# A perceiver block on 8 cores: small operations in TensorE's waits, decay and swap tiles made on chip, head parities interleaved, a new load plan, and the output on two queues

## The chip, the cores and the metric

One Trainium2 chip; the program runs on all 8 of its cores. The time is the device time in microseconds (us) of the slowest core, from one launch. Each core computes one half (64 tokens) of one of the four batches, but reads all 128 tokens of its batch where attention needs them. No core waits for another.

## What is computed

For each of 4 batches with 128 tokens and width E = 1024, three residual layers in a row:

```python
x = x + xattn(layernorm(x), mask, ctx, ctx)   # Q = h Wq + bq; K, V: the last 128 of the 2048 context
                                              # rows are replaced by h Wk + bk, h Wv + bv;
                                              # softmax(Q K^T / 32 + mask) V
x = x + attn(layernorm(x))                    # 16 heads of 64, rotary q and k, scores * r[h] ** (i - j) for i >= j,
                                              # no softmax; then RMS norm with rms_w, then Wo
x = x + ffn(layernorm(x))                     # BitNet: 8-bit quantised activations, ternary weights;
                                              # silu(x Wg) * (x Wu), RMS norm with ln_weight, Wd; inner width 4096
```

A ternary weight is clip(round(w / mean|w|), -1, 1), with the mean over the whole matrix. So no tile of a matrix can be rounded before all 16 MB of it have landed and have been summed.

## The kernel before, in words

**Loads.** All large inputs go through SyncE's DMA queue in one order, `ORDER`, which dma_order() (line 101) builds: `LOADS` lists 71 attention units of 512 KB (8 each of Wq, Wk, Wv, 15 context tiles, then 8 each of the second attention's K, Q, V and O weights), and `GATE_BEFORE`, `UP_BEFORE`, `DOWN_BEFORE` (lines 82 to 84) say ahead of which unit each of the 48 feed-forward tiles of 1 MB goes (16 gate, 16 up, 16 down, called G0 to G15, U0 to U15, D0 to D15 here; k0 is the first tile of Wk, v4 the fifth of Wv, c12 the thirteenth context tile). SyncE works strictly in this order: before a unit it waits until the previous unit in the same ring slot is used (line 368), before a feed-forward tile until the room is free: U tiles go where ternary G tiles freed room, D tiles where U tiles did (lines 381 to 404). A wait holds up everything behind it.

**Stages.** TensorE: transposes of the normed tokens, q projection (L929), context keys transposed (L949) and scored (L974) in four blocks of 512 keys. Block b has scores, four units of the k or v projection, transposes of the softmaxed scores (L981), and values (L996) with the next block's key transposes between them. In the last block v's bias is added by four K=1 matmuls (L1046) ahead of block_values. Then the second norm: DVE's statistics, transpose_tokens(1) (L918), two identity matmuls that copy the core's own tokens (L1054), K, Q and V projections, rotary on DVE, head scores (L1081: all even heads, then all odd ones), times a decay tile on DVE (L817), head outputs (L1091), the RMS norm, the output projection (L938), between whose units stand four matmuls that spread ln_weight over the partitions (L1113), the third norm and 8-bit quantisation, gate and up products (L1133), the hidden norm, transposes, and the down product (L1167), 32 steps in the order of the D tiles.

**Weights.** ScalarE and VectorE share the sums of absolute values (L457 on ScalarE, L629 and L625 on VectorE), the rounding to int16 (L471, L469 on ScalarE, L664, L662 on VectorE) and VectorE clips to ternary (L671, L666). The dictionaries of lines 86 to 98 say at which named point of each engine's instruction order which of these are done; `SUMMED_ON_DVE` and `ROUNDED_ON_DVE` say which tiles are VectorE's. The mean of a matrix is one tiny matmul (L1007) at the points of `MEAN_MATMUL`; VectorE turns it into a scale (L645, L647).

**Hidden layer.** For each of four column blocks ScalarE does silu (L591), VectorE multiplies by the up product and by ln_weight, ScalarE squares with a sum (L596), in this order: silu 0, square 0, silu 1, square 1, with weight sums between. The two halves of the width are swapped between partitions by a matmul with the tile `swap` (L945, L1150).

ScalarE's own DMA queue carries small constants: identity, biases, `swap` (64 KB), `decay` (512 KB, issued at L546 after own tokens are copied), rotary, norm weights, the mask of blocks 2 and 3. The output leaves in two DMAs from SyncE (L412).

## Time and profile before

| what | us |
|---|---|
| median of 2 runs | 330.55 (327.77 and 333.33) |
| the profiled execution, its own time | 327.5 |
| its span on the slowest core (core 2) | 325.7 |
| spans of the 8 cores | 318.2 to 325.7 |
| PE, DVE, ACT busy on core 2 | 237.9, 168.1, 154.6 |
| bytes moved by core 2's DMA | 90.39 MB, mean 278 GB/s |

Times inside the profile count from the first instruction of the core. PE is TensorE, DVE VectorE, ACT ScalarE, SPq and ACTq the DMA issues on SyncE's and ScalarE's queues. PEclk is the granted clock of TensorE, 1.0 for 2.4 GHz and 0.5 for 1.2 GHz. An idle time in square brackets stands before the row's instruction, with what ended it.

### The profile page before, as it was taken

How to read it: one execution, taken by the hardware profiler on the slowest of the kernel's cores; microseconds unless marked ns; L12 is line 12 of the kernel's file. 1: busy time of each engine (PE TensorE's matmuls, PEld its weight loads, DVE VectorE, ACT ScalarE, POOL GpSimd, SP SyncE). 2: the span in 40 equal slices, each digit the busy share in tenths (PEclk: the TensorE clock that was granted, in tenths of full speed). 3: DMA queues.
4: the chain of work that ended last, by engine and by line, in shares of the span. 5: the costliest groups of instructions: out<-in, count | busy, mean ns of one | idle time of the engine just before them, and what ended most of it. 6: DMA issues, size and time to landing. Idle time of an engine off the chain costs nothing.

```text
span 325.7 us, 2387 instructions; the slowest of 8 cores (318.2 to 325.7 us)
## 1 busy us (share of the span) xinstructions
PE 237.9 (73%) x842; PEld 112.8 (35%) x842; DVE 168.1 (52%) x212; ACT 154.6 (47%) x161; POOL 4.4 (1%) x16
## 2 busy tenths in 40 slices
PE   0598866798799486969975797877978939913374
PEld 0443522543265133534332342122474214502121
DVE  1300610252035289379953798999721051447993
ACT  1101200179522639073010393799318645986993
POOL 0000000000000000000000000000000010000000
PEclk9999999999589969869959599799765987985559
DMA  6999999999799956999999999799999999950001
GB/s 161 329 322 309 294 333 318 323 319 340 254 286 271 341 219 209 325 335 333 333 339 333 340 332 321 255 296 315 346 338 324 338 335 346 319 238 0 0 0 34
DMA packets 18910, 90.39 MB, mean 278 GB/s; under 512 B 2377, under 2 KB 2761, under 8 KB 12754
## 3 DMA queue, kind: packets, MB, share of 16 engines
q1 hardware_dynamic: 17728, 88.87, 83.3%
q10 hardware_dynamic: 1170, 1.36, 1.6%
q8 instruction: 7, 0.11, 0.1%
q14 instruction: 5, 0.04, 0.1%
HBM read 89.96 MB, written 0.26 MB: 277 GB/s over the span
## 4 chain that ended last, share of the span: by engine, by line
DMA 35%; PE 32%; DVE 14%; ACT 12%; issue 4%; ACTq 1%; POOL 0%; SPq 0%; DVEq 0%; POOLq 0%
DMA ring<-wx 18%; PE ps L929 10%; DMA ffn_raw<-wf 7%; PE ps L996 6%; ACT junk L457 5%; PE ps L938 5%; DMA ring<-wl 4%; DMA ring<-ctx 3%; PE ps L949 3%; DVE tern L671 3%; DVE w L664 3%; ACT w L471 2%; ACT w L469 2%; DMA x<-x_in 2%; PE ps L1081 2%
## 5 line engine op out<-in xcount | busy, mean ns | idle before, releaser
L929 PE MATMUL ps<-ring,xT 128*128 128x512 f32 x160 | 81.9, 664 | 18.7 <-DMA ring<-wx 16.3
L457 ACT ACTIVATE junk<-ffn_raw 128x2048 fp8e4<-128x2048 f32 (+1 forms) x33 | 62.1, 1883 | 20.9 <-DMA ffn_raw<-wf 19.1
L929 PEld LDWEIGHTS ps<-ring,xT 128*128 128x128 f32 x160 | 32.3, 212 | 65.1 <-issue 42.2
L471 ACT ACTIVATE w<-ffn_raw,wscale 128x2048 int16<-128x2048 f32 x25 | 48.0, 1990 | 10.1 <-DVE wscale L647 9.8
L671 DVE TENSOR_SCALAR tern<-w 128x2048 fp8e4<-128x2048 int16 (+1 forms) x38 | 41.7, 1139 | 1.4 <-ACT w L471 0.6
L629 DVE TENSOR_REDUCE absacc<-ffn_raw 128x1 f32<-128x2048 f32 x15 | 33.5, 2279 | 7.1 <-DMA ffn_raw<-wf 7.1
L996 PE MATMUL ps<-ring,pT 128*128 128x512 f32 x60 | 33.5, 693 | 3.8 <-DVE pT L748 3.8
L974 PE MATMUL ps<-keysT,qT 128*128 128x512 f32 x64 | 28.4, 597 | 0.9 <-DVE keysT L710 0.9
L488 ACT COPY keysT<-ps 128x512 f32<-128x512 f32 x15 | 8.8, 584 | 32.4 <-PE ps L949 32.3
L710 DVE COPY keysT<-ps 128x512 f32<-128x512 f32 x15 | 10.3, 691 | 22.8 <-PE ps L949 22.8
L949 PE MATMUL ps<-ident,ring 128*128 128x128 f32 x120 | 17.2, 293 | 3.2 <-DMA ring<-ctx 2.4
L949 PEld LDWEIGHTS ps<-ident,ring 128*128 128x128 f32 x120 | 15.5, 154 | 9.2 <-issue 6.3
L1167 PE MATMUL ps<-tern,hqT 128*64 128x512 bf16 x64 | 12.3, 534 | 8.0 <-DVE tern L666 7.7
L974 PEld LDWEIGHTS ps<-keysT,qT 128*128 128x128 f32 x64 | 12.4, 195 | 16.5 <-issue 16.5
L996 PEld LDWEIGHTS ps<-ring,pT 128*128 128x128 f32 x60 | 12.0, 219 | 14.9 <-issue 10.4
L664 DVE TENSOR_SCALAR w<-ffn_raw,wscale 128x2048 int16<-128x2048 f32 x13 | 16.7, 1281 | 0.0
L1133 PE MATMUL ps<-tern,xqT 128*64 128x512 fp8e4 x128 | 15.8, 414 | 0.7 <-ACT xqT L580 0.7
L518 ACT ACTIVATE sc<-sc,negmax 128x512 f32<-128x512 f32 x4 | 2.9, 717 | 28.2 <-DVE negmax L737 28.2
L918 PE MATMUL ps<-ident,stage 128*128 128x128 f32 x16 | 3.9, 426 | 15.7 <-DVE stage L692 15.7
L938 PE MATMUL ps<-ring,xT 128*64 128x512 f32 x32 | 9.9, 729 | 5.7 <-DMA ring<-wl 5.5
L481 ACT COPY xT<-ps 128x512 f32<-128x512 f32 x2 | 1.2, 586 | 26.9 <-PE ps L918 26.9
L469 ACT ACTIVATE w<-ffn_raw,wscale 128x4096 int16<-128x4096 f32 x3 | 11.0, 3696 | 0.0
(144 smaller groups left out, 185.0 us busy)
## 6 DMA issues: line engine op xcount, KB each, us to landing
ffn_raw<-wf SPq DMA_DIRECT2D x48, 1024.0 KB, 17.2
ring<-wl SPq DMA_DIRECT2D x32, 512.0 KB, 8.5
ring<-wx SPq DMA_DIRECT2D x24, 512.0 KB, 15.2
ring<-ctx SPq DMA_DIRECT2D x15, 512.0 KB, 8.8
x<-x_in SPq DMA_DIRECT2D x1, 512.0 KB, 6.5
sc<-mask SPq DMA_DIRECT2D x2, 256.0 KB, 14.8
sc<-mask ACTq DMA_DIRECT2D x2, 256.0 KB, 10.7
asb<-decay ACTq DMA_DIRECT2D x1, 512.0 KB, 9.5
```

What stands on the lines that cost most here:

```text
L457: nc.scalar.activation(junk[:, cols], raw[f][:, cols], ACT.Abs, accum_out=absacc[:, f:f + 1], saturate=False).then_inc(abs_act, 1)
L469: nc.scalar.activation(w162[r], raw2[r][:].rearrange("p (h c) -> p h c", h=4), ACT.Copy, scale=wscale[:, m:m + 1]).then_inc(round_act, 1)
L471: nc.scalar.activation(w16[r], raw[r].rearrange("p (h c) -> p h c", h=2), ACT.Copy, scale=wscale[:, m:m + 1]).then_inc(round_act, 1)
L629: nc.vector.tensor_reduce(absacc[:, f:f + 1], raw[f], AX.X, ALU.add, apply_absolute_value=True).then_inc(abs_dve, 1)
L664: link(nc.vector.tensor_scalar(w16[r], raw[r].rearrange("p (h c) -> p h c", h=2), scale, 1.0, ALU.mult, ALU.min))
L671: nc.vector.tensor_scalar(tern[r][:, :, :], w16[r], -1.0, 1.0, ALU.max, ALU.min, **clamp).then_inc(ternary, 1)
L929: ins = nc.tensor.matmul(ps[:, b + h, :], lhs[:, c, :], ring[SLOT[units[c]]][:, 512 * h:512 * h + 512], start=(c == 0), stop=(stop and c = ...
L938: ins = nc.tensor.matmul(ps[OWN * h:OWN * h + OWN, b, :], lhs[:, c, 0:OWN], ring[SLOT[units[c]]][:, 512 * h:512 * h + 512], start=(c == 0) ...
L949: ins = nc.tensor.transpose(ps[:, b + c // 4, (c % 4) * P:(c % 4 + 1) * P], src[:, c * P:(c + 1) * P], ident[:])
L974: ins = nc.tensor.matmul(ps[:, 6, :], qT[:, c, :], keysT[:, c, :], start=(c == 0), stop=(c == EB - 1))
L996: ins = nc.tensor.matmul(ps[:, 2 + h, :], pT[:, c, :], values[:, 512 * h:512 * h + 512], start=(c == 0), stop=(c == BT - 1))
L1133: ins = nc.tensor.matmul(ps[OWN * t:OWN * t + OWN, b, :], xqT[:, c, :], tern[f][:, c % 2, 512 * t:512 * t + 512], start=(c == 0), stop=(c ...
```

## The change

v's bias matmuls move from ahead of the last block's transposes to behind them, and VectorE copies pT ahead of vnew. The own-token matmuls wait for x and stand ahead of the second token transposes; ScalarE's copy goes with them. The spread matmuls leave the output projection: one stands after it, one after each of the two exchanges that follow, two after the second. Head scores alternate between even and odd heads, and both VectorE waits (a_done) are signalled at the end. Four groups of three matmuls on `ones` (keep_busy) are put ahead of TensorE's waits between V projection and output projection. The decay tile is made by 16 exponentials on ScalarE from a 32 KB tile of distances, the swap tile by two copies on VectorE. In the hidden layer silu of block i+1 stands ahead of the square of block i. The mask comes in contiguous blocks. The second half of the output is issued by ScalarE. The plan of loads, sums and roundings is another one throughout.

```diff
-GATE_BEFORE = [7, 8, 12, 12, 14, 16, 20, 21, 22, 22, 23, 27, 28, 28, 28, 28]
-UP_BEFORE = [34, 36, 37, 38, 38, 38, 39, 39, 40, 41, 42, 43, 44, 44, 45, 47]
-DOWN_BEFORE = [59, 63, 63, 70, 70, 71, 71, 71, 71, 71, 71, 71, 71, 71, 71, 71]
-
-ACT_SUMS = {'keys03': 12, 'keys13': 15, 'keys21': 19, 'own': 31, 'output': 39, 'gated0': 41, 'gated1': 42, 'gated2': 44, 'hidden': 46}
-ACT_ROUNDS = {'exp2': 11, 'scores3': 18, 'own': 34}
-DVE_SUMS = {'scores0': 3, 'pt0': 4, 'merged0': 7, 'max2': 16, 'hidden0': 21}
-DVE_TERNS = {'max2': 5, 'keys22': 8, 'keys23': 16, 'krot': 32}
-MEAN_SUM = {'hqb': 2, 'tokens': 1, 'scores2': 0}
-MEAN_TAKE = {'tokens': 1, 'hqb': 2, 'max2': 0}
-MEAN_MATMUL = {'thq': 2, 'weights20': 0, 'q0': 1}
+GATE_BEFORE = [1, 9, 14, 15, 17, 21, 21, 22, 23, 24, 25, 27, 28, 28, 28, 29]
+UP_BEFORE = [36, 36, 36, 36, 37, 37, 38, 40, 40, 41, 41, 42, 42, 42, 46, 46]
+DOWN_BEFORE = [59, 63, 68, 69, 71, 71, 71, 71, 71, 71, 71, 71, 71, 71, 71, 71]
+
+ACT_SUMS = {'exp0': 2, 'keys02': 3, 'keys03': 9, 'scores2': 15, 'keys22': 17, 'own': 32, 'residual': 38, 'tokens': 40, 'gated0': 42, 'squared1': 44, 'squared3': 47}
+ACT_ROUNDS = {'scores2': 2, 'keys20': 12, 'keys23': 16, 'own': 35}
+DVE_SUMS = {'pt0': 5, 'keys03': 12, 'hidden0': 18}
+DVE_TERNS = {'max2': 3, 'keys20': 6, 'keys21': 9, 'scores3': 16, 'krot': 32, 'hqb': 36}
+MEAN_SUM = {'hqb': 2, 'tokens': 1, 'max2': 0}
+MEAN_TAKE = {'max2': 0, 'tokens': 1, 'hqb': 2}
+MEAN_MATMUL = {'thq': 2, 'weights21': 0, 'k7': 1}
...
-ROUNDED_ON_DVE = ((0, 2, 6, 8, 9, 10, 11, 13), (0, 1, 9), (0, 2, 4, 6, 12))
-SUMMED_ON_DVE = ((0, 5, 7, 11, 15), (0, 2, 3, 4, 6, 9, 11, 13, 15), (14,))
+ROUNDED_ON_DVE = ((0, 2, 5, 7, 10, 11, 14), (0, 4, 11), (0, 1, 2, 3, 7, 12, 14))
+SUMMED_ON_DVE = ((1, 5, 7, 8, 15), (1, 3, 5, 8, 10, 11, 15), (14,))
...
-            for h in range(2):
-                sp.dma_start(out[:, 512 * h:512 * h + 512],
-                             xd[OWN * h:OWN * h + OWN, :]).then_inc(out_landed, 16)
+            sp.dma_start(out[:, 0:512], xd[0:OWN, :]).then_inc(out_landed, 16)
...
-            take_tokens(1)
-
             act.wait_ge(own_done, 1)
             nc.scalar.copy(xd[:], ps[:, 6, :]).then_inc(xd_act, 1)
-
-
-            act.dma_start(asb[:], decay).then_inc(decay_landed, 16)
+            take_tokens(1)
+
+
+            act.dma_start(dist[:], dist_in).then_inc(dist_landed, 16)
             weights_at("own")
             act.wait_ge(ltk_done, 1)
             nc.scalar.copy(lkT[:, 0:4, :].rearrange("p c t -> p (c t)"), ps[:, 6, :]).then_inc(lkT_act, 1)
             weights_at("lkT")
+            act.wait_ge(dist_landed, 16)
+            for h in range(NH):
+                ins = nc.scalar.activation(asb[:, h % 2, (h // 2) * OWN:(h // 2 + 1) * OWN], dist[:], ACT.Exp, scale=-SLOPES[h])
+            ins.then_inc(decay_made, 1)
...
+            for ic in range(IC):
+                gated(ic)
+                if ic:
+                    squared(ic - 1)
+            squared(IC - 1)
...
+            act.wait_ge(y_done, 1)
+            act.dma_start(out[:, 512:E], xd[OWN:P, :]).then_inc(out_landed, 16)
...
+            for h in range(2):
+                nc.vector.tensor_copy(swap[:, OWN * h:OWN * h + OWN], ident[:, P - OWN - OWN * h:P - OWN * h]).then_inc(swap_made, 1)
...
+                dve.wait_ge(pt_done, b + 1)
+                nc.vector.tensor_copy(pT[:].rearrange("p c t -> p (c t)"), ps[:, 7, :]).then_inc(pT_ready, 1)
                 if b == KB - 1:
                     dve.wait_ge(v_done, 1)
...
-            dve.wait_ge(decay_landed, 16)
+            dve.wait_ge(decay_made, 1)
...
+            def keep_busy(b, n):
+
+                for _ in range(n):
+                    nc.tensor.matmul(ps[:, b, 0:P], ones[:], ones[:], start=True, stop=True)
+
...
                 ins.then_inc(pt_done, 1)
+                if b == KB - 1:
+                    pe.wait_ge(bv_landed, 16)
+                    for h in range(2):
+                        ins = nc.tensor.matmul(ps[:, h, :], ones[0:1, :], bvrow[:, 512 * h:512 * h + 512], start=False, stop=True)
+                    ins.then_inc(v_done, 1)
...
-            transpose_tokens(1)
-
+            pe.wait_ge(x_added, 2)
             for h in range(2):
                 ins = nc.tensor.matmul(ps[OWN * h:OWN * h + OWN, 6, :], ident[:, 0:OWN], x[:, 512 * h:512 * h + 512],
                                        start=True, stop=True)
             ins.then_inc(own_done, 1)
+            transpose_tokens(1)
...
             ins.then_inc(ltq_done, 1)
+            keep_busy(5, 3)
...
-            for par in range(2):
-                rows = slice(HD * par, HD * par + HD)
-                for hp in range(NH // 2):
+            for hp in range(NH // 2):
+                for par in range(2):
+                    rows = slice(HD * par, HD * par + HD)
                     ins = nc.tensor.matmul(ps[:, (5, 2)[par], hp * OWN:(hp + 1) * OWN], lkT[rows, hp, :], lqT[rows, hp, :],
                                            start=True, stop=True)
-                ins.then_inc(a_done, 1)
+                    if hp == NH // 2 - 1:
+                        ins.then_inc(a_done, 1)
+            keep_busy(4, 3)
...
             ins.then_inc(o_done, 1)
+            keep_busy(4, 3)
...
             across(ssq[:], 7, 1, xswap_done)
+            keep_busy(5, 3)
...
+            spread(0)
             pe.wait_ge(xstats_ready, 1)
             across(stats[:, 0, :], 3, 6, xswap_done)
+            spread(1)
 
             pe.wait_ge(xmax_ready, 1)
             across(amax[:, 0:1], 3, 1, xswap_done)
-            pe.wait_ge(consts_made, 2)
+            spread(2)
+            spread(3)
+            pe.wait_ge(consts_made, 1)
```

## Rows read from the trace of the kernel before

**Rows 1.** The page: its first line, and DMA issues (size, us from issue to landing)
```profile
span 325.7 us, 2387 instructions; the slowest of 8 cores (318.2 to 325.7 us)
...
asb<-decay ACTq DMA_DIRECT2D x1, 512.0 KB, 9.5
out<-xd SPq DMA_DIRECT2D x2, 128.0 KB, 2.3
```

**Rows 2.** Windows, core 2: busy per engine, PEclk, DMA share, GB/s
```profile
84.00:92.00 8.00, 7.23 (x13) 2.97 (x13) 0.77 (x2) 3.48 (x6) 0.00 (x0) 0.50 0.81 241
116.00:128.00 12.00, 10.20 (x30) 4.92 (x29) 10.32 (x15) 9.05 (x8) 0.00 (x0) 0.85 0.51 179
128.00:204.00 76.00, 61.00 (x144) 27.55 (x144) 55.38 (x56) 26.07 (x30) 0.75 (x2) 0.82 0.99 330
...
288.00:291.00 3.00, 0.00 (x0) 0.00 (x0) 1.39 (x2) 2.02 (x6) 0.00 (x0) 0.88 0.59 246
```

**Rows 3.** The chain that ended last: start us, us, what
```profile
94.78 20.63 DMA ring<-wx
...
126.31 12.37 DMA ffn_raw<-wf
...
253.97 1.05 PE ps L1113 x2
```

**Rows 4.** Timeline of SyncE's queue, at 119 us
```profile
119.33 2.48 SPq L378 DMA_DIRECT2D ring<-ctx  x2
```

**Rows 5.** Timeline, last attention block: v's bias, transposes, values
```profile
160.59 1.98 PE L1046 MATMUL ps<-bvrow,ones 1*128 1x512 f32 x4
...
164.03 1.12 PE L981 MATMUL ps<-ident,sc 128*128 128x128 f32 x4 [1.46 <-ACT sc L518]
...
165.93 7.83 PE L996 MATMUL ps<-ring,pT 128*128 128x512 f32 x12 [0.78 <-DVE pT L748]
```

**Rows 6.** Timeline, second norm: own tokens
```profile
180.38 1.97 PE L918 MATMUL ps<-ident,stage 128*128 128x128 f32 x8 [4.90 <-DVE stage L692]
...
183.23 1.98 PE L1054 MATMUL ps<-x,ident 128*64 128x512 f32 x4 [0.88 <-DVE xT L696]
```

**Rows 7.** Timeline 205 to 248 us: ScalarE's roundings, head scores, head outputs
```profile
205.33 24.72 ACT L471 ACTIVATE w<-ffn_raw,wscale 128x2048 int16<-128x2048 f32 x13 [7.13 <-DVE wscale L647]
...
237.56 4.92 PE L1081 MATMUL ps<-lqT,lkT 64*128 64x64 f32 x32 [0.88 <-ACT lqT L552]
...
242.53 0.69 DVE L817 TENSOR_TENSOR asb<-ps,asb 128x512 f32<-128x512 f32 x1 [1.91 <-PE ps L1081]
243.27 1.98 PE L1091 MATMUL ps<-vtok,asb 128*64 128x64 f32 x32 [0.78 <-DVE asb L817]
...
246.57 0.72 ACT L570 ACTIVATE oT<-ps,wrms 128x64 f32<-128x64 f32 x3
```

**Rows 8.** Timeline 262 to 275 us: output projection's end, sums, first gate
```profile
262.15 1.91 ACT L457 ACTIVATE junk<-ffn_raw 128x2048 fp8e4<-128x2048 f32 x1 [4.09 <-DMA ffn_raw<-wf]
...
262.26 0.75 DVE L839 SCALAR_TENSOR_TENSOR xd<-ps,rstd,xd 128x512 f32<-128x512 f32 x1 [14.34 <-PE ps L938]
...
268.83 0.58 ACT L580 COPY xqT<-ps 128x512 bf16<-128x512 bf16 x1 [2.21 <-PE ps L1123]
...
273.17 1.28 ACT L591 ACT_TABLE_LOAD   x1 [3.76 <-PE ps L1133]
```

**Rows 9.** Timeline 293 to 302 us: hidden layer's end, third mean
```profile
293.27 1.91 ACT L457 ACTIVATE junk<-ffn_raw 128x2048 fp8e4<-128x2048 f32 x1
...
296.94 2.28 DVE L629 TENSOR_REDUCE absacc<-ffn_raw 128x1 f32<-128x2048 f32 x1
...
299.13 1.21 DVE L625 TENSOR_REDUCE absacc<-ffn_raw 128x1 f32<-128x1024 f32 x1
...
301.70 2.00 ACT L471 ACTIVATE w<-ffn_raw,wscale 128x2048 int16<-128x2048 f32 x1 [2.10 <-DVE wscale L647]
```

**Rows 10.** The tail's end
```profile
322.41 1.18 SPq L412 DMA_DIRECT2D out<-xd  x2
```

63 lines of the change are left out of this document (27 added, 36 removed).

## The prediction

> **What bounds the kernel now.** The page's head gives the span, 325.7 us on core 2, and the DMA issues the sizes [rows 1]; the profiled execution took 327.5, so 1.8 us lie outside the span. The median of the runs shown, 330.55, is 3 us above that execution; my sum is made against 327.5. Next I read windows. The reader is to see that the DMA is busy nearly always, share 0.99 and 330 GB/s for 76 us on end, and that it has two gaps before: 84 to 92 us with share 0.81 and 116 to 128 us with 0.51 [rows 2]. At 291 us it has moved its last weight [rows 2]. Then the chain: a tile of Wv issued at 94.78 lands only 20.63 us later, behind the last gate tiles, and TensorE stands until then [rows 3]; SyncE's next context tile waits for that unit to be used and is issued at 119.33 [rows 4], when the queue has run dry. So loads set the time up to the V projection, and SyncE's in-order waits make the gaps. From 236 us it is a compute chain: head scores, outputs, output projection, quantisation, hidden layer. There ScalarE mixes weight sums with silu and square; the last whole sum before the quantised hidden layer ends at 295.2 (293.27 + 1.91, and a read of the accumulator), 4 us after the last weight landed [rows 2, 9]. The third scale is ready at 301.7; from there 18.5 us of ScalarE's rounding, and then the output [rows 9, 10].
>
> **Fewer bytes.** Decay (512 KB) becomes a tile of distances of 128x64 numbers (32 KB), and the swap tile (128x128, 64 KB) is made on VectorE: 0.56 MB at 330 GB/s, 1.7 us, less the distances' own 0.1: 1.6 us [rows 1, 2].
>
> **The load plan.** Gaps are 0.19 x 8 = 1.5 us and 0.49 x 12 = 5.9 us, 7.4 in all [rows 2]. What closes them, by the lists: k7 stood behind G0 to G10 and now stands behind G0 to G8, 2 MB or 6.4 us less ahead of it. Tile v0 stood behind G15 and stands before it, so v0's room comes free while G15 and v1 to v3 (2.5 MB, 8 us) still load, and c12 is no longer issued into an empty queue. ScalarE's sums at keys03 go up to 9 and not 12, so exp 1 doesn't wait for G10. Against it: the first scale is asked for one unit later (weights21), exp 2 stands behind a wait for it and a rounding of 2.0, and U0 to U3 are put ahead of v5, so that SyncE holds v5 until G5 is ternary, v6 until G7, v7 until G9; these ternaries are made by VectorE between its copies of keys. I count 5.0 of 7.4 as won: the first gap whole, and of the second a third lost to those waits. Bounds: nothing (the idle time only moves), and 7.4. From 128 to 204 us the queue never ran dry, so it has some cover, but it can't run far ahead of the ternaries. With the bytes the load lead at the V projection is 6.6 us.
>
> **Bias.** Four matmuls of 1.98 in sum stood in time in which TensorE waited for exp 3: they ended at 162.57 and the transposes began at 164.03. Now they lie between transposes and values, where 0.78 is idle [rows 5]: 1.2 longer on block 3. pT is copied ahead of vnew, which is needed only by the last of four value tiles. **Own tokens**: 1.98 stood between the token transposes and the K projection, and TensorE idled 4.90 before those transposes [rows 6]; now it runs in that idle time: 2.0 less. Both edits shift TensorE where transfers are at 0.99, so they mostly change when rooms come free; I take them at nothing in the sum, with 1.2 against and 2.0 for as bounds.
>
> **Decay on chip.** 16 exponentials of 128x64. The nearest row is oT's: three in 0.72, so 0.24 each, 3.8 in all; the upper bound is 16 x 0.31 = 5.0 [rows 7]. They follow ScalarE's 13 roundings (to 230.05) and the copy of lkT, and queued behind them is the copy of lqT, for which head scores wait at 237.56 [rows 7]. So 230.6 + 3.8 = 234.4, beside the V projection: free, with 2 us of cover. If the second scale came no earlier while V ended 6 earlier, it would cost 4. It comes earlier as well: U15 is issued ahead of K7, and own's sums start sooner. The two swap copies are small and have 200 us of cover.
>
> **Head parities.** The 32 recorded matmuls take 4.92, K=64 with even heads first. Heads' outputs, also 32 of 64 columns, alternate column halves and take 1.98 [rows 7]. Alternating row halves lets one half's weights load beside the other's product. Bounds: 4.92 (no overlap) and 1.98; I take 3.2, a bit nearer to the outputs' row, since only the half of the array changes. But VectorE could multiply the even heads during the odd ones; now both multiplications of 0.69 follow, so 0.7 comes back: 1.0 less. The Trainium skill (TensorEngine Tiling (Array Packing), Tiling Modes) says that tiles operate independently and can run weight load and matmul in parallel; at two row tiles that would be 2.5, a net 1.7, and the outputs' 1.98 agrees with such overlap though not for rows. **Keep_busy**: 12 small matmuls, each group in a wait of 0.6 to 0.9 us; the idle times shown are 0.88 and 0.78 [rows 7]. At best head scores to output projection run at the full clock (2 to 4 us), at worst each group overshoots by 0.2. I take nothing: see the next paragraph for why more would not help.
>
> **Spread.** Four matmul pairs of 1.05 each stand between units of the output projection [rows 3]; now spread 0 runs while VectorE computes xd and its statistics, spread 1 after an exchange, 2 and 3 after the next, against 2.21 that ScalarE's copy waited and VectorE's quantisation [rows 8]. 4.2 less, 0.3 back. With the parities, 4.9 less (1.0 + 3.9). The last unit of the output projection is used at 262.26 [rows 8].
>
> **The hidden layer, anew.** ScalarE's order decides. D5 landed at 262.15 [rows 8], D15 about 290.5 [rows 2], so a tile comes each 2.8 us. With a lead of 6.6: D5 at 255.6, its sum (2.1) ends at 257.7, which now stands ahead of the copy xqT. The chain would bring the copy at 268.8 - 6.6 - 4.9 = 257.3, so it starts at 257.7: here a faster TensorE stops helping. Copy to 258.3; sums of D6 (to 260.4) and D7 (lands 261.2, to 263.3), new ahead of silu; table load 1.28, silu 0 (0.7) to 265.3; D8, D9 to 269.5; silu 1, square 0, silu 2, square 1 (3.0) to 272.5; D10, D11 to 276.7; silu 3, squares 2 and 3 to 279.0; D12, D13 to 283.2. That sum ended at 295.3: 12.1 less. Six tile sums and no wait for VectorE's product stand between silu 0 and there, where seven and four waits stood. The quantisation, D14 on VectorE (2.28), D15's half (1.21) and the mean follow as before [rows 9]; D15 lands at 283.9, early enough. Roundings in the tail: ScalarE has three double and four single tiles before and after, 18.5 us, so nothing. **Output**: one issue for each queue instead of 1.18 for two on one [rows 10]: 0.6 less.
>
> **Sum.** 12.1 + 0.6 = 12.7; 327.5 - 12.7 = 314.8, forecast 315.
>
> **Rivals.** (a) The gaps only move: rooms still come free at the pace of ternaries and TensorE, and the lead is 1.6, for the bytes. ScalarE's list then ends 5.0 later: 319.8. For it: the ternaries' pace; against it: v0 ahead of G15. (b) All 7.4 is won, and the clock stays up: lead 9.0, 312.4 or a little less. For it: own tokens give 2 us on the way; against it: the range of rates, and that 8 cores draw more at once. (c) Slower: SyncE stands before v5, v6 and v7 until ternaries are made, TensorE then waits for v7, with block 3 and the second norm behind it. The place is between 128 and 165 us; the price is up to the 12.4 that a tile issued in this stage took to land [rows 3]. Nothing of the gaps is won: 319.8 + 12.4 = 332.2. It decides from 7.7 us on. A milder form, 5 us, gives 324.8, about no change. (d) TensorE's clock falls more with more pieces of waiting: without parity and spread gains the copy xqT is late by 4.9, less the 0.4 that it already waits: 319.3, the same as (a).
>
> **How the numbers follow.** Forecast 0.45, (a) and (d) 0.25, (b) 0.14, (c) mild 0.10, (c) full 0.06. The likeliest alone is 312.5 to 318. The range reaches from (b) with 2 us of clock, 310, to the edge of (c) mild, 324. Within 2% is about what a measurement of this kernel can tell from no change; 2% below 330.55 is 323.9. Faster by over 2%: 0.80, within: 0.14, slower: 0.06.
>
> **What would show it.** Right: DMA share above 0.9 in the windows 84 to 92 and 112 to 124, last weight landed near 284, head scores near 3.2, no pause in the output projection, third scale near 289.5, tail of 20.7 unchanged. The step at most risk is the 5.0: if DMA share stays at 0.5 anywhere between 110 and 160, it is (a) or (c). If ScalarE is seen waiting for D5 to D7 for over 2 us ahead of silu 0, the lead was less than 6.6. If the copy lqT waits for exponentials, decay's cover was gone.

## The result, and the profile after

The kernel after takes 321.36 us (median of 11 runs, 319.29 to 323.45), the one before 329.38 in the same series (10 runs); the ratio is 0.9787, with a 95% interval of 0.9744 to 0.9831. That is 7.0 us less, where 12.7 were forecast. The profiled execution took 321.43 us: 6.1 less than 327.5. Some executions of a program on 8 cores fall into a slower state of the chip, whatever the kernel: medians of times here are over all runs, ratios and their intervals over the runs outside that state.

The page of the kernel after: its first line, the DMA share in 40 slices of 8 us, and the bytes.
```profile
span 319.6 us, 2452 instructions; the slowest of 8 cores (309.9 to 319.6 us)
...
DMA  6999999999999947999999998899999999990001
...
DMA packets 18766, 89.83 MB, mean 281 GB/s; under 512 B 2489, under 2 KB 2745, under 8 KB 12610
```
Bytes fell by 0.56 MB, as they should. The deepest hole in the DMA line is in slices 15 and 16 (112 to 128 us), where the kernel before has its own [rows 2]. Windows of core 6, the slowest (busy time and count of each engine, granted clock, DMA share, GB/s), show it closely:
```profile
84.00:88.00 4.00, 3.13 (x16) 1.93 (x16) 1.75 (x3) 1.86 (x5) 0.00 (x0) 1.00 0.97 326
...
112.00:116.00 4.00, 2.07 (x3) 0.84 (x3) 2.46 (x2) 0.00 (x0) 0.00 (x0) 0.50 0.61 215
116.00:120.00 4.00, 4.00 (x10) 1.85 (x9) 1.94 (x4) 1.65 (x1) 0.00 (x0) 0.82 0.21 40
120.00:124.00 4.00, 2.77 (x16) 1.75 (x14) 3.86 (x4) 2.87 (x6) 0.00 (x0) 1.00 0.53 186
128.00:204.00 76.00, 55.10 (x144) 23.76 (x142) 52.55 (x59) 35.95 (x37) 0.75 (x2) 0.93 0.96 323
196.00:204.00 8.00, 6.35 (x18) 2.48 (x18) 5.39 (x9) 3.67 (x2) 0.00 (x0) 0.79 0.69 242
...
248.00:252.00 4.00, 1.08 (x4) 0.20 (x4) 0.00 (x0) 1.06 (x3) 0.00 (x0) 0.82 1.03 357
252.00:256.00 4.00, 3.45 (x8) 0.59 (x8) 0.00 (x0) 1.29 (x2) 0.00 (x0) 0.50 1.02 323
```
The first gap of before (84 to 92 us, 0.81 [rows 2]) is closed: 88 to 92 us has 0.97 as well. The second still stands, some 4 us earlier and as deep; it is 6.6 us of idle time in the three windows, where the prediction counted 5.9. A new one opens at 196 to 204 (0.69, where 128 to 204 had 0.99 [rows 2]). From 248 us TensorE does 1.08 us of work in 4, and its clock goes to 0.50.

The chain that ended last (start, us, what) tells which loads are late:
```profile
92.87 21.33 DMA ring<-wx
...
117.80 0.13 PE ps L1035 x2
...
118.15 0.18 DVE wscale L663
...
118.35 1.30 DVE w L680
...
119.67 1.24 DVE tern L687
...
180.56 15.67 DMA ring<-wl
...
237.13 15.38 DMA ring<-wl
...
295.64 0.17 DVE wscale L663
295.84 3.71 ACT w L474
```
The 20.63 us of before [rows 3] are 21.33 now, and behind them stand the first mean's matmul (L1035), the scale, a rounding and the first ternary tile, before a buffer of raw weights is free. New are 15.67 us until K7, the last tile of the second attention's K projection, has landed, and 15.38 until the last tiles of the output projection have. The third scale comes at 295.8, where 289.5 was forecast and the kernel before had 301.7 [rows 9]. From there the tail is what it was: 20.7 us from 295.84 to SyncE's output at 316.55.

TensorE's timeline on that core, from head scores to the quantised tokens:
```profile
235.58 2.00 PE L1105 MATMUL ps<-lqT,lkT 64*128 64x64 f32 x32 [0.21 <-ACT lqT L559]
...
242.66 4.51 PE L961 MATMUL ps<-ring,oT 128*64 128x512 f32 x20
248.84 1.08 PE L961 MATMUL ps<-ring,oT 128*64 128x512 f32 x4 [1.66 <-DMA ring<-wl]
...
252.55 3.76 PE L961 MATMUL ps<-ring,oT 128*64 128x512 f32 x8 [2.63 <-DMA ring<-wl]
256.24 2.07 PE L1142 MATMUL ps<-lnw 8*128 8x512 f32 x2
...
261.28 3.77 PE L1142 MATMUL ps<-lnw 8*128 8x512 f32 x4
264.98 0.61 PE L1157 MATMUL ps<-identb,xqb 128*128 128x128 bf16 x4
```
Head scores went from 4.92 [rows 7] to 2.00. The granted clock differed too: in the 4.92 us of the kernel before it was 0.66, in these 2.00 us 1.00. The output projection begins well and then stands twice for its own weights. After that stand the clock is at 0.50 of its full 2.4 GHz, that is at 1.2, and each spread pair costs 2.07, where the prediction used 1.05 [rows 3].

One core's trace is a thin base where eight cores differ by 10 us. So here are the same points from all eight cores of each kernel's profiled execution. Medians over the cores, us from the start of the span (the clock is the mean granted one from 236 to 252 us):

| kernel | head scores start, take | output projection, start to end | quantised tokens transposed | third scale | span | clock |
|---|---|---|---|---|---|---|
| before | 235.32, 3.47 | 244.92 to 259.42 | 265.79 | 299.09 | 323.35 | 0.69 |
| after | 231.80, 2.00 | 239.23 to 251.62 | 260.30 | 291.22 | 315.25 | 0.86 |
| plan_alone | 234.16, 3.36 | 243.96 to 257.88 | 263.98 | 297.13 | 321.40 | 0.68 |
| edits_alone | 229.24, 2.00 | 236.31 to 252.06 | 260.74 | 293.34 | 317.45 | 0.81 |
| o_first | 230.72, 2.00 | 237.81 to 244.89 | 252.77 | 288.34 | 312.45 | 0.86 |
| spread_back | 230.31, 2.18 | 237.75 to 256.48 | 262.88 | 294.53 | 318.60 | 0.75 |
| heads_back | 232.25, 3.36 | 240.97 to 251.33 | 259.33 | 290.33 | 314.40 | 0.71 |
| silu_free | 230.50, 2.00 | 237.94 to 245.88 | 253.74 | 289.37 | 313.45 | 0.90 |

The limit of such a table: the kernel after, taken a second time on another chip (changed_again), has 231.95, 252.41 and 292.20 in the columns for scores, projection's end and third scale, within 1 us; but one pair of identical kernels below differs by 6. The median span over the cores ranges from 314.1 to 317.0 us in 12 executions of the kernel after. So a difference of under 3 us in the table is a hint and no more.

### The profile page after: what moved, and what is told of

The parts are those of the page before. It is cut to its first block, busy times and chain, and to the rows that moved or that the text cites. A ratio compares the mean times of both kernels' runs of the same rounds, so it can differ in the third digit from the quotient of the medians.

```text
span 319.6 us, 2452 instructions; the slowest of 8 cores (309.9 to 319.6 us)
## 1 busy us (share of the span) xinstructions
PE 229.9 (72%) x866; PEld 108.0 (34%) x866; DVE 162.9 (51%) x211; ACT 162.1 (51%) x182; POOL 4.4 (1%) x16
## 4 chain that ended last, share of the span: by engine, by line
DMA 40%; PE 35%; DVE 9%; ACT 9%; issue 4%; SPq 1%; POOL 0%; DVEq 0%; ACTq 0%; POOLq 0%
DMA ring<-wl 16%; PE ps L952 12%; DMA ring<-ctx 12%; DMA ring<-wx 11%; PE ps L1024 5%; PE ps L997 4%; PE ps L1167 4%; ACT w L474 3%; DVE tern L687 3%; PE ps L972 3%; PE ps L1142 2%; ACT w L476 2%; PE ps L961 2%; ACT junk L462 2%; DMA x<-x_in 2%
## 5 line engine op out<-in xcount | busy, mean ns | idle before, releaser
L462 ACT ACTIVATE junk<-ffn_raw 128x2048 fp8e4<-128x2048 f32 (+1 forms) x35 | 66.0, 1886 | 15.8 <-DMA ffn_raw<-wf 14.0
L476 ACT ACTIVATE w<-ffn_raw,wscale 128x2048 int16<-128x2048 f32 x26 | 49.9, 1992 | 13.4 <-DVE wscale L663 13.4
L645 DVE TENSOR_REDUCE absacc<-ffn_raw 128x1 f32<-128x2048 f32 x13 | 29.2, 2280 | 20.5 <-DMA ffn_raw<-wf 20.5
L1024 PE MATMUL ps<-ring,pT 128*128 128x512 f32 x60 | 28.1, 596 | 2.6 <-DVE pT L761 2.6
L972 PEld LDWEIGHTS ps<-ident,ring 128*128 128x128 f32 x120 | 14.0, 146 | 18.9 <-DMA ring<-ctx 12.3
L997 PEld LDWEIGHTS ps<-keysT,qT 128*128 128x128 f32 x64 | 12.1, 190 | 15.9 <-issue 15.8
L1201 PE MATMUL ps<-tern,hqT 128*64 128x512 bf16 x64 | 10.1, 466 | 10.2 <-DVE hqT L922 8.7
L680 DVE TENSOR_SCALAR w<-ffn_raw,wscale 128x2048 int16<-128x2048 f32 x12 | 15.4, 1282 | 0.0
L1024 PEld LDWEIGHTS ps<-ring,pT 128*128 128x128 f32 x60 | 10.4, 190 | 11.7 <-issue 8.9
L961 PE MATMUL ps<-ring,oT 128*64 128x512 f32 x32 | 9.3, 722 | 4.3 <-DMA ring<-wl 4.3
```

What stands on the lines that cost most here:

```text
L462: nc.scalar.activation(junk[:, cols], raw[f][:, cols], ACT.Abs, accum_out=absacc[:, f:f + 1], saturate=False).then_inc(abs_act, 1)
L476: nc.scalar.activation(w16[r], raw[r].rearrange("p (h c) -> p h c", h=2), ACT.Copy, scale=wscale[:, m:m + 1]).then_inc(round_act, 1)
L645: nc.vector.tensor_reduce(absacc[:, f:f + 1], raw[f], AX.X, ALU.add, apply_absolute_value=True).then_inc(abs_dve, 1)
L680: link(nc.vector.tensor_scalar(w16[r], raw[r].rearrange("p (h c) -> p h c", h=2), scale, 1.0, ALU.mult, ALU.min))
L961: ins = nc.tensor.matmul(ps[OWN * h:OWN * h + OWN, b, :], lhs[:, c, 0:OWN], ring[SLOT[units[c]]][:, 512 * h:512 * h + 512], start=(c == 0) ...
L972: ins = nc.tensor.transpose(ps[:, b + c // 4, (c % 4) * P:(c % 4 + 1) * P], src[:, c * P:(c + 1) * P], ident[:])
```

## The experiments

### The plan and the edits apart

plan_alone is the kernel before with all the new lists; edits_alone is the kernel after with all the old ones (its edit is shown, in part):
```
-GATE_BEFORE = [1, 9, 14, 15, 17, 21, 21, 22, 23, 24, 25, 27, 28, 28, 28, 29]
+GATE_BEFORE = [7, 8, 12, 12, 14, 16, 20, 21, 22, 22, 23, 27, 28, 28, 28, 28]
-ACT_SUMS = {'exp0': 2, 'keys02': 3, 'keys03': 9, 'scores2': 15, 'keys22': 17, ...}
+ACT_SUMS = {'keys03': 12, 'keys13': 15, 'keys21': 19, 'own': 31, 'output': 39, ...}
...
```

> The kernel before with the changed kernel's lists of loads, sums, roundings and means, and none of its edits. Theory L (single late loads hold TensorE: the wait at v0 and v1, K7 behind U14 and U15, O6 and O7 behind D2 and D3, so the plan alone moves the gaps more than it closes them): the first gap is closed, the gap near 116 us stays at 5 to 7 us, head scores begin 0 to 3 us earlier than before; time 325 to 328.5. Theory M (the plan wins its lead, and the edits give it back): 321 to 324.

> The changed kernel with the lists of the kernel before. Theory L: in the old order D1 to D2 stand ahead of O0 and nothing ahead of O4 to O6, so the output projection finds its weights; head scores, spread and own tokens save their 4 to 6 us up to the quantisation, time 320 to 324. Theory M: edits cost, time 327 or more.

The kernel before took 327.67 in this series. plan_alone: 325.70, ratio 0.998 (0.9931 to 1.0028). edits_alone: 322.25, 0.9864 (0.9804 to 0.9924), so 4.5 us less. The plan by itself can't be told from nothing; the edits are the larger part. Windows of plan_alone, core 3, its slowest, show where the idle time went:
```profile
84.00:92.00 8.00, 6.02 (x28) 3.46 (x28) 2.42 (x4) 2.42 (x6) 0.00 (x0) 0.99 1.01 343
112.00:124.00 12.00, 9.22 (x29) 4.96 (x30) 10.59 (x13) 8.14 (x8) 0.00 (x0) 0.89 0.84 270
128.00:204.00 76.00, 62.26 (x134) 26.33 (x136) 47.43 (x53) 30.88 (x35) 0.75 (x2) 0.75 0.89 299
```
The first gap is closed, the second mostly, and 128 to 204, at 0.99 before [rows 2], has 0.89: 8 us of idle time stand there instead. Core 3 is an extreme; the median core of plan_alone is idle for 2.2 us from 112 to 128, 1.0 from 128 to 192 and 3.0 from 192 to 212, that of the kernel before for 3.8, 0.0 and 1.8. Summed over all windows up to the last landing, 1 less the share times the length, the DMA is idle for 11.5 us in the kernel before and for 11.5 in plan_alone (medians over the cores); its last weight lands at 287.0 instead of 288.5. The idle time moved and wasn't won.

edits_alone came out as expected in time, but not for the expected reason: its output projection doesn't find its weights. TensorE's timeline, core 6, its slowest:
```profile
242.02 6.23 PE L961 MATMUL ps<-ring,oT 128*64 128x512 f32 x28
253.36 1.90 PE L961 MATMUL ps<-ring,oT 128*64 128x512 f32 x4 [5.12 <-DMA ring<-wl]
```
The old list too has two D tiles ahead of the last output tile, O7: the two entries 70 of DOWN_BEFORE, D3 and D4. TensorE waits 5.1 to 8.2 us for output weights on the eight cores of edits_alone (median 6.6), 2.0 to 4.8 in the kernel after (4.1), and on none of the cores of the kernel before or of plan_alone. So the edits bring TensorE to a landing that was late all along. In the new lists one D tile less stands ahead of O7.

### Output weights first

SyncE's timeline in the kernel after, core 6, shows what it issues ahead of the last weights of the output projection:
```profile
228.05 7.06 SPq L385 DMA_DIRECT2D ring<-wl  x5
235.15 0.43 SPq L412 DMA_DIRECT2D ffn_raw<-wf  x1
235.62 0.71 SPq L385 DMA_DIRECT2D ring<-wl  x1
236.38 0.70 SPq L412 DMA_DIRECT2D ffn_raw<-wf  x1
237.13 1.19 SPq L385 DMA_DIRECT2D ring<-wl  x2
```
Five output units of 512 KB, then D2 (1 MB), the sixth, D3 (1 MB), and the last two. o_first puts D2 and D3 behind all eight:
```
-DOWN_BEFORE = [59, 63, 68, 69, 71, 71, ...]
+DOWN_BEFORE = [59, 63, 71, 71, 71, 71, ...]
```

> The changed kernel with D2 and D3 behind O7 in SyncE's order, nothing else. Theory L: O6 and O7 land 2 MB or 6 us earlier, TensorE's 4.3 us of idle in the output projection go to under 1, its clock is at 2.4 GHz to its end, quantised tokens are there 5 to 7 us earlier; ScalarE's sums of D5 to D7 then wait for their landing, so the third scale is 3 to 5 us earlier, time 316.5 to 319 against 321.4. Rival (the last landing sets the scale, as bytes are the same): no change, within 1 us.

317.92, ratio 0.9727 (0.9657 to 0.9798). TensorE's timeline, core 2, its slowest:
```profile
241.75 7.09 PE L961 MATMUL ps<-ring,oT 128*64 128x512 f32 x32
248.77 1.12 PE L1142 MATMUL ps<-lnw 8*128 8x512 f32 x2
...
256.77 0.61 PE L1157 MATMUL ps<-identb,xqb 128*128 128x128 bf16 x4
261.79 0.64 PE L1167 MATMUL ps<-tern,xqT 128*64 128x512 fp8e4 x2 [4.41 <-ACT xqT L587]
```
The projection runs in one piece of 7.09 us, a spread pair costs 1.12, and the transposes come 8 us earlier than in the kernel after. Then TensorE stands 4.41 us for ScalarE's copy. ScalarE's timeline of the same core tells what the copy waited for:
```profile
259.26 1.91 ACT L462 ACTIVATE junk<-ffn_raw 128x2048 fp8e4<-128x2048 f32 x1 [2.12 <-DMA ffn_raw<-wf]
...
261.17 0.57 ACT L587 COPY xqT<-ps 128x512 bf16<-128x512 bf16 x1
```
It is the sum of D5, whose tile landed at 259.26. This is the place where the prediction said that a faster TensorE stops helping; it becomes the bound once the projection isn't held up. Of 7.5 us won at the transposes (table), 2.9 are left at the third scale. In time the ratio is 0.6% below that of the kernel after, 2.0 us, from another series and with overlapping intervals; v_first, below, which keeps D2 and D3 where they are, took 1.7 us more than o_first in the same series.

silu_free is o_first with ScalarE's sums put later, so that copy and silu don't wait for landings; all_three adds a later place for the first scale's mean and for the last two gate tiles:
```
+ACT_SUMS = {..., 'residual': 37, 'tokens': 38, 'gated0': 40, 'squared1': 43, 'squared3': 47}
```

> o_first (D2, D3 behind O7) with ScalarE's list moved: sums up to D4 ahead of the copy xqT for up to D5, up to D5 ahead of silu 0 for up to D7, up to D7 behind it for up to D9, up to D10 behind square 1 for up to D11. In o_first the copy xqT waited 3.7 us behind the sum of D5. Expected: copy xqT 3 to 4 us earlier than in o_first; as ScalarE's total is the same and D15 lands about 286.4, the third scale comes 1 to 3 us earlier, time 315.5 to 317.5 against 317.9. Rival (ScalarE's work, not its order, sets the end): within 0.5 us of o_first.

> silu_free with G14 behind v0, G15 behind v3, and the first mean after v3 (weights23). v_first moved the gap from 112 to 116 us on to 116 to 124, since v3 stood behind the wait for the mean. Theory L: c12 to c14 and v4 are issued before the mean, the DMA share of 112 to 128 us rises from 0.61 to 0.8 or more, and the lead at the V projection grows by 1 to 3 us; time 313 to 316. Rival (the gap's length is set by the way from G15's landing to the ternary of G1, 8 us, with the rooms full): share below 0.7, time within 1 us of silu_free.

Beside a kernel before of 329.98: silu_free 321.49, 0.9764 (0.9707 to 0.9822); all_three 323.77, 0.9703 (0.957 to 0.9837), whose four runs lie 12 us apart. Neither can be told from o_first's 0.9727. The first gate unit does start earlier (255.7 against 257.0, medians over the cores), but the third scale is at 289.4 in silu_free against 288.3, no earlier. ScalarE's order, as tried, doesn't set the end of this stage; that the last landings do is the likely reason, and no run tries it.

### The second gap

v_first puts the first mean's matmul one unit later (weights22) and the last two gate tiles, G14 and G15, behind v0 and v2 of the first attention:
```
-GATE_BEFORE = [..., 28, 28, 28, 29]
+GATE_BEFORE = [..., 28, 28, 29, 31]
-MEAN_MATMUL = {'thq': 2, 'weights21': 0, 'k7': 1}
+MEAN_MATMUL = {'thq': 2, 'weights22': 0, 'k7': 1}
```

> The changed kernel with G14 behind v0 and G15 behind v2, and the first mean one unit later. Theory L (the second gap is TensorE coming late to v0 and v1, at 1.2 GHz): v0 and v1 land 3 us earlier, c12 and c13 are issued 3 us earlier while G14, G15 still load, the idle share of 112 to 124 us falls from 6.6 to under 3 us, and the lead at the V projection grows by 1 to 3 us. Rival (the ternaries set the pace after it): the gap closes, but the idle time shows up between 128 and 204 us and the time stays within 1 us.

319.61, 0.978 (0.970 to 0.986): the ratio of the kernel after. Windows of v_first, core 7, its slowest:
```profile
116.00:120.00 4.00, 3.92 (x6) 1.77 (x7) 3.11 (x5) 2.90 (x4) 0.00 (x0) 0.50 0.24 97
120.00:124.00 4.00, 2.73 (x13) 2.37 (x12) 3.97 (x5) 2.00 (x2) 0.00 (x0) 0.69 0.34 52
```
The queue runs dry as before: 5.7 us of idle time in these two windows. The sequence in the chain of the kernel after stays as it was: V unit, mean, scale, rounding, ternary tile. This order of issue shifts the hole; an order that closes it wasn't found.

### Parts of the edits undone

spread_back puts the four spread pairs back between units of the output projection. heads_back runs even heads first again, without the small matmuls that fill waits:
```
+                if 3 <= c < 3 + IC:
+                    nc.tensor.matmul(ps[:, 4 + ic, :], lnw[:, 1, ic * P:(ic + 1) * P], ...)
-            spread(0)
...
+            for par in range(2):
+                for hp in range(NH // 2):
-            keep_busy(5, 3)
```

> The changed kernel with the four spread matmuls back between the units of the output projection. In the changed kernel's trace TensorE idles 4.3 us there for O6 and O7, and spread 2 and 3, run at 1.2 GHz, end 1.9 us after the quantised tokens are ready. Theory L (gains before the late loads are swallowed): the output projection ends at the same time or at most 1 us later, the quantised tokens' transposes start 1.5 to 2.5 us earlier after it, time 0 to 2 us less than the changed kernel. Rival (the forecast's step: the move takes 3.9 us off the path): 2 to 4 us more than the changed kernel.

> The changed kernel with even heads first, then odd ones, and without keep_busy. Theory L: head scores take 3.4 to 4.9 us for 2.0 and the clock falls to 1.2 GHz, the output projection starts 3 to 5 us later, but its last units wait less for O6 and O7, so it ends at most 1 us later and the time is within 1 us of the changed kernel. Rival (heads lie on the path): 3 to 5 us more.

spread_back: 324.80, 0.9879 (0.9807 to 0.995). heads_back: 322.64, 0.9774 (0.9681 to 0.9866). By the table, the spread is worth 3.3 us at the third scale (294.53 against 291.22), near the 3.9 forecast, and more than the 0 to 2 that were expected of this run. TensorE's timeline of spread_back, core 5:
```profile
246.97 1.33 PE L1141 MATMUL ps<-lnw 8*128 8x512 f32 x2 [0.68 <-DMA lnw<-lnw_in]
248.24 1.28 PE L961 MATMUL ps<-ring,oT 128*64 128x512 f32 x4
...
256.32 2.07 PE L1141 MATMUL ps<-lnw 8*128 8x512 f32 x2
258.32 1.98 PE L961 MATMUL ps<-ring,oT 128*64 128x512 f32 x4
```
The clock fell in this stretch, and pairs and units both cost half as much again at its end as at its start.

heads_back is another matter: scores take 3.36 instead of 2.00 and the projection starts 1.7 us later (240.97 against 239.23), and yet it ends at 251.33, where the kernel after ends it at 251.62. Interleaved heads and the held clock are real (0.86 against 0.71 from 236 to 252), and worth nothing at that point, because the projection's last weights land late either way: TensorE's wait for them is 0.3 us in the median core here and 4.1 in the kernel after. The head scores of heads_back also part two causes: all eight cores ran them at a granted clock of 1.00, so at the full clock the order of the heads alone takes 3.36 to 2.00, and the rest of the 4.92 in [rows 7] belongs to the clock of 0.66.

mask_alone is the kernel before with the mask split in four pieces that are whole in memory, mask_back undoes that in the kernel after:
```
-                        sp.dma_start(sc[:, b, :], mask[b])...
+                        sp.dma_start(sc[:, b, :], mask[:, 512 * b:512 * b + 512])...
```

> The kernel before with only the mask laid out in contiguous blocks. Over the medians of 8 cores the first scale is at 117.9 us before and at 113.0 in edits_alone, though the own tokens, heads and spread come only later; of the edits ahead of it only the mask, the swap tile and the output's half touch loads. Theory K (the strided mask slows the queue: 260 to 287 GB/s at full share behind its issue at 92.6): the first scale comes 1.5 to 4 us earlier, time 1 to 3 us less than before. Rival (spread between profiles): first scale within 1 us of before, time within 1 us.

> The changed kernel with the mask read in strided rows as before. Theory K: first scale and V projection 1.5 to 4 us later than in the changed kernel, time 1 to 3 us more. Rival: within 1 us.

mask_alone 328.92, mask_back 320.20, before 331.48. This series has no ratios. The span's median over the cores, and of these the median over the runs, is 322.8 for mask_alone and 323.0 for the kernel before, 314.2 for mask_back. The first scale, by which the expectation was to be judged, comes at 113.0 in the profile of mask_alone and at 117.9 in that of the kernel before, as theory K has it, but also at 115.4 in mask_back and 114.1 in the kernel after, 1.3 apart. The layout does nothing that shows in the spans; a worth of 1 or 2 us isn't excluded.

### K7 earlier, and a worth that stays open

In the chain of the kernel after, 15.67 us pass until K7 has landed, and TensorE stands 4.93 of them idle. k7_first takes the mean's matmul from in front of it and issues two up tiles behind it; k7_again is the same kernel on another chip, beside changed_again, the kernel after unchanged:
```
-UP_BEFORE = [..., 42, 42, 42, 46, 46]
+UP_BEFORE = [..., 42, 42, 42, 47, 47]
-MEAN_MATMUL = {'thq': 2, 'weights21': 0, 'k7': 1}
+MEAN_MATMUL = {'thq': 2, 'weights21': 0, 'q0': 1}
```
old_plan_o_first has the old lists but for o_first's and silu_free's; k7_o_first and k7_o_silu are k7_first with o_first's, and with o_first's and silu_free's.

> The changed kernel with U14 and U15 behind K7 and the second mean after q0. Theory L (single late loads hold TensorE): in the changed kernel TensorE idles 4.3 us for K7, which stands behind U14 and U15, and the DMA share of 192 to 212 us is 0.81 in the median of the cores, against 0.91 before. Here K7 lands 6 us earlier, the share is 0.9 or more and head scores start 1 to 2.5 us earlier. Since O6 and O7 still stand behind D2 and D3, and the time is bound there by bytes, the third scale gains only what the closed gap is worth, 1 to 2 us. Rival: U15's sum becomes late, the second scale is 1 to 2 us later, no gain.

> The changed kernel's edits with the old lists for gate and up tiles, D2 and later behind O7, and silu_free's list for the down tiles. Theory L: head scores start as in edits_alone, near 229.2 in the median of the cores (231.8 in the changed kernel), the output projection takes 7 us for 15.8, so the quantised tokens are ready near 251 to 252 and the third scale at 286 to 288 against 288.3 in o_first; time 0 to 2 us under o_first. Rival (the new plan is worth something behind the V projection too): 1 us or more over o_first.

> The changed kernel itself, on the same chip as the three others of this call, since the runs so far compare across chips that differ by more than 1 us. Expected ratio to before 0.975 to 0.983, head scores near 231.8 in the median of the cores.

> k7_first once more, beside the changed kernel. Theory L: head scores 2 to 4.5 us earlier than in changed_again, idle DMA share of 192 to 212 us halved, third scale 2 to 4 us earlier, time 1 to 4 us less. Rival (chips and profiles differ, not the kernels): both within 1 us of changed_again.

> K7 ahead of U14, U15, and D2, D3 behind O7, together. Theory L: both late loads are gone, head scores as in k7_again, output projection in 7 to 8 us; the copy xqT then waits for the sum of D5, so of the 4 to 5 us won in the projection 2 to 3 reach the third scale; 2 to 4 us under k7_again. Rival (bytes bound): within 1 us of k7_again.

> k7_o_first with silu_free's list. silu_free gained nothing over o_first in the third scale (289.4 and 288.3 in the medians). Theory: the sums of D12 to D15 behind their landings end the stage, whatever stands ahead of silu: within 1 us of k7_o_first. Rival: 1 to 3 us less.

Beside a kernel before of 331.48: k7_first 319.61, old_plan_o_first 319.22. k7_first's profile looked like 4 us won: head scores at 227.47 and third scale at 286.78 in the medians over cores. Beside another of 331.50, on another chip: changed_again 322.36, k7_again 322.14, k7_o_first 319.96, k7_o_silu 319.87. Here the medians of the kernel after and of k7 are 0.2 us apart, and k7_again's profile has 233.13 and 292.11. So one profile was no proof of 4 us.

But the runs don't refute it either. The ratios are 0.9738 (0.9672 to 0.9805) for changed_again and 0.9604 (0.9524 to 0.9685) for k7_again, 4.4 us apart; the second rests on two runs only, 316.86 and 319.37, and the profiled execution, 322.14, is neither of them. The median span over cores and runs is 316.2 for both, and on the first of the two chips 311.7 for k7_first against 314.2 for mask_back, which is the kernel after but for the mask. A worth of 0 to 4 us stays open.

k7_o_first has 0.966 (0.9614 to 0.9706) and k7_o_silu 0.9655 (0.9596 to 0.9715). That is 2.6 and 2.8 us below changed_again, from which k7_o_first differs by the places of K7 and of D2 and D3 together; k7_again, which differs by K7's alone, has the lower ratio of the three, from its two runs. So the gain of D2 and D3 behind O7 is seen in one series in time, 1.7 to 2.0 us, and in the waits of every profile: for output weights TensorE stands 0.4 us at most on any core of o_first, k7_o_first, k7_o_silu and old_plan_o_first. ScalarE's later sums again add nothing.

old_plan_o_first is as fast as k7_first. With D2 and later behind O7 (and silu_free's sums, which gave nothing by themselves) it has the third scale at 288.55 (median over its cores) with the old gate and up lists, and o_first has 288.34 with the new ones. Once the output weights are out of the way, then, nothing is left to see of the new plan, as in plan_alone.

### Who limits the rate

Two profiles of one kernel, on two chips, lie 6 us apart, and closed gaps gave nothing that shows. That asks whether the transfers run at a rate of their own. one_core and four_cores are the kernel after, launched on the first 1 or 4 cores; the halves of the other cores aren't computed.
```
-    nc = _bacc.Bacc("TRN2", target_bir_lowering=False, num_devices=CORES)
+    nc = _bacc.Bacc("TRN2", target_bir_lowering=False, num_devices=4)
```

> The changed kernel run on core 0 alone; the other cores' halves are not computed, and core 0's is returned in their place. Over the medians of 8 cores the last weight lands at 280 to 287 us in all kernels after the change, while the idle time of the DMA varies from 10.4 to 14.3 us and its rate while busy from 325 to 337 GB/s, more where more is idle. Theory S (the 8 cores share a bandwidth, so a closed gap is given back as a lower rate): alone, the rate while busy is 345 GB/s or more, and the last weight lands 8 us or more earlier than 285. Rival (each core's queue is at its own limit, 325 to 331): rate while busy within 325 to 332, and the last weight at 283 to 286.

> The changed kernel run on cores 0 to 3; the halves of cores 4 to 7 are not computed, and those of cores 0 to 3 are returned in their place. Theory S with one limit for all 8 cores: rate while busy as on one core. Theory S with a limit for each pair or die: rate as with 8 cores, 325 to 332. Rival (own limit): the same as on one core and on eight.

one_core takes 284.50 (282.25 and 286.75), four_cores 316.81 (316.12 and 317.49), beside 330.40 for the kernel before. The page of one_core, first line and the slices of 7.1 us:
```profile
span 285.0 us, 2452 instructions
...
DMA  7999909999999779999996198989999999900001
GB/s 274 409 414 408 416 25 353 398 423 396 368 419 420 315 242 398 423 370 421 422 424 251 29 415 304 313 300 390 369 400 406 423 423 416 384 9 0 0 2 37
```
and the same line of the kernel after, on 8 cores:
```profile
GB/s 167 307 328 319 342 281 307 334 325 343 337 327 325 332 128 236 308 326 343 325 343 341 322 351 317 215 311 281 329 283 313 338 344 332 339 367 36 0 2 33
```
Both have the digit 9 for most of these slices. A lone core moves up to 424 GB/s with it, and one of eight mostly 300 to 350: a busy share near 1 says that transfers are under way, not how fast they go. Over all the time in which it transfers (bytes over busy time) the lone core has 395 GB/s, and the eighteen 8-core profiles of this study have 325 to 337 (median over cores). Its loads end near 249 us, in the slice with 384 GB/s, where the kernel after has its last weight at 285. Four cores get no more than eight: four_cores has 325 to 333 GB/s from 128 to 204 us, and 334 over its busy time. So it isn't all eight cores that share one limit, but a smaller group of them; which cores make up the group wasn't tried. The Trainium skill (HBM Reference, Specifications (TRN2)) says that the two cores of a domain share its bandwidth, that a core alone gets about 425 GB/s and with both streaming each about 358; the runs agree with sharing and, in the lone core's best slices (424), with the second, and measure 325 to 337 for the third.

For the gaps this may have a consequence. On the chip on which these four ran, plan_alone and edits_alone have 10.7 us of idle DMA time on average and move their bytes at 328.1 GB/s while busy; o_first and v_first have 14.1 us and 332.3 GB/s. Of 273 us of transfer 1.3% is 3.5 us: as much as the idle time differs. In the series of the mask, k7_first and old_plan_o_first, with 1.3 us more idle time than the two mask kernels, have a rate 1.0% higher; among spread_back, heads_back, silu_free and all_three, 1.5 us more go with only 0.2%. This would be so if whoever leaves no gap transfers more slowly in the rest. But a queue that is served faster also runs dry more often, and the runs don't tell the two apart. Shown is that a core's rate depends on its neighbours (one_core); that a closed gap is given back in it stays argued.

## Why the prediction was wrong

Its steps against the medians over the cores (before minus after, from the table):

| step | forecast | after | o_first |
|---|---|---|---|
| lead when head scores start | 6.6 | 3.5 | 4.6 |
| scores and outputs, to the output projection | 1.0 | 2.2 | 2.5 |
| output projection to the quantised tokens | 3.9 | -0.2 | 5.9 |
| from there to the third scale | 0.6 | 2.4 | -2.3 |
| third scale | 12.1 | 7.9 | 10.8 |
| end | 12.7 | 8.1 | 10.9 |

Of the 4.2 us that the kernel after lacks at the third scale, the lead lacks 3.1 and the output projection 4.1; scores and the hidden layer gave 1.2 and 1.8 more than forecast, so the misses partly cancel.

**The step that failed first: "I count 5.0 of 7.4 as won".** The lists do move k7 and v0 as described, and the gap at 84 to 92 closed. But the gap at 116 stayed, and a third one opened at 196. plan_alone shows it cleanest: the same idle time, 11.5 us, elsewhere, and a ratio of 0.998. The bytes were right, 0.56 MB. edits_alone, without any new list, has a lead of 6.1 us at the head scores (table), and plan_alone 1.2, where both together have 3.5. By these profiles the lead comes from the edits, though beside the bytes' 1.6 the prediction took own tokens and bias at nothing. The mechanism was that of rival (a), "the gaps only move"; it had 0.25 together with (d), and the argument against it, v0 ahead of G15, only moved the hole. I also priced a gap at its length times the rate, as if the rate were the core's own, which one_core shows it isn't.

**The step that failed second: the output projection as compute alone.** "From 236 us it is a compute chain" holds for the kernel before, where no core waits for output weights. The sum took 4.9 us (heads 1.0, spread 3.9) off this chain, as if the weights landed in time for a TensorE that comes 11.5 earlier, and "No pause in the output projection" stood among the signs. I read UP_BEFORE and GATE_BEFORE for what they put in front of V and K tiles, and didn't read DOWN_BEFORE: the new list puts D2 and D3 ahead of the last two output tiles, 2 MB, 6.4 us by the price of my own load plan, and the old one has D3 and D4 ahead of the last. From the projection's start to the tokens it takes 20.87 us in the kernel before, 21.07 after, 24.43 in edits_alone and 14.96 in o_first. The wait took in sum what spread and heads saved.

**Heads**: 4.92 to 3.2 was forecast, 2.00 came, level with the outputs' 1.98 [rows 7]. The Trainium skill (TensorEngine Tiling (Array Packing), Tiling Modes) has tiles that load weights and multiply in parallel; the prediction's reading of it, 2.5, was nearer than its own 3.2. Both start from 4.92, which was taken at a granted clock of 0.66; at the full clock the runs go from 3.36 to 2.00, so tiles did overlap, by a factor of 1.7. **Keep_busy**, counted as nothing, stands beside a clock of 1.00 from 236 to 248 us on core 6; heads_back, without it and with the old order of heads, has 0.71 where the kernel after has 0.86 (table), and the two weren't tried apart. Neither is worth time while the output weights are late.

**Spread**: near in size, 3.3 measured (spread_back) and 3.9 forecast, though pairs took up to 2.07 us in both kernels of that comparison, at a clock of 0.50, where the forecast's 1.05 is a pair at the full one. **Decay**: right. The copy lqT still waited for TensorE, not for exponentials, in ScalarE's timeline of core 6:
```profile
234.74 0.58 ACT L559 COPY lqT<-ps 128x512 f32<-128x512 f32 x1 [6.88 <-PE ps L1094]
```
**Bias**: it stands where it should (158.11 to 160.02 in TensorE's timeline of core 6), and from the transposes' start to the values' it takes 2.44 where it took 1.90 [rows 5], 0.5 more, not 1.2; it wasn't tried alone. **Own tokens**: they did move into idle time. At the second norm TensorE is 8.3 us earlier than in [rows 6], on the slowest core of each, and loses part of it to K units that land late, K7 above all:
```profile
172.06 1.97 PE L936 MATMUL ps<-ident,stage 128*128 128x128 f32 x8 [2.25 <-DVE stage L708]
...
196.28 3.51 PE L952 MATMUL ps<-ring,xT 128*128 128x512 f32 x4 [4.93 <-DMA ring<-wl]
```
**ScalarE ahead of the gate**: that the copy xqT waits for D5's sum was right as a bound, seen in o_first and hidden in the kernel after, where TensorE came later than D5. **Tail and output**: 20.7 as forecast; the output gave 0.2, not 0.6 (the median span less the median third scale, 24.26 before and 24.03 after). **Rival (c)**: the chain does show a V tile that took 13.39 us to land from 142.33, and TensorE stood 1.42 and 2.59 for V tiles, but the values behind it start at 160.02, 5.9 earlier than in [rows 5], and edits_alone, without the new plan, is no faster in all.

What stays open: how much of the 7.0 us the plan gives beside the edits (0.9787 against 0.9864, 2.5 us, with intervals of 1.4 and 2.0 to either side and from two series), and whether closed gaps are given back in the rate. The one D tile less ahead of O7 may be all of these 2.5 us, since old_plan_o_first, with the old gate and up lists, is level with o_first; that is argued, from two chips.

## What to carry to other kernels

When a load plan is changed, write the new queue out to its end, and ask of each tile not only what it was moved ahead of, but which small, urgent one stands behind it. Ask it of the old queue too when compute is made faster: D3 and D4 stood ahead of the last output tile in the kernel before and cost nothing there, and the edits alone ran into them for 6.6 us. A gap in a core's DMA is worth its length only if the rate is the core's own, so measure one core alone before pricing gaps. And where a compute edit makes an engine wait longer for data that comes no earlier, its gain is nothing until the data does: the same interleaved heads took 1.4 us less, and were worth nothing at the end of the projection.

## What the runs showed of the hardware

- One core alone moves up to 424 GB/s in a slice and 395 over its busy time, each of four or eight cores 325 to 337 over its busy time, with a DMA share near 1 in the full slices of all of them. The kernel's time goes from 321 to 284.5 us with it.
- 32 matmuls of 64 rows by 64 columns take 2.00 us with alternating row halves at the full clock, 3.36 with one half first at the full clock (all cores of heads_back), and 4.92 [rows 7] at a granted clock of 0.66.
- After TensorE stood 1.66 and 2.63 us for weights, the granted clock was 0.50 from 252 to 268 us on core 6, and the same spread pair cost 2.07 us in place of 1.12 (o_first).
- Medians over eight cores of one profiled execution differ by up to 6 us at the same point of the same kernel (k7_first and k7_again, 227.47 and 233.13 at the head scores) and agree within 1 us in another pair, both pairs on two chips each; over 12 executions of the kernel after the median span over the cores ranges over 3 us. A difference of 3 us between single profiles, even over eight cores, is no finding.
